# Graph layer and top-2 expert layer on one core: expert biases read in place, first batch in halves, landed counts read earlier

### Which function is being tuned?

```python
B, N, D, H, E, K = 8, 1024, 128, 512, 8, 2

def gnn(x, adj, eps, W1, b1, rms_w, W2, b2):
    agg = eps * x + einsum('bnm,bmd->bnd', adj, x)
    h = silu(rmsnorm(agg @ W1 + b1, rms_w))
    return h @ W2 + b2

def experts(x, Wg, bg, W1, b1, W2, b2):
    scores = einsum('bsd,ed->bse', x, Wg) + bg
    top_s, top_i = top_k(scores, K)
    probs = softmax(top_s)
    combine = sum(probs[..., None] * one_hot(top_i, E), axis=-2)
    out = 0
    for e in range(E):
        h = relu(x @ W1[e].T + b1[e])
        out += combine[..., e:e+1] * (h @ W2[e].T + b2[e])
    return out

x = x + gnn(layernorm(x), adj, ...)
x = x + experts(layernorm(x), ...)
```

### Which lines change?

- The biases are a tensor of their own and stay where they are. ScalarE and VectorE read the tile's expert number from the table into a register, once per tile each, and address the biases by it. The per-tile weight copy carries 512 KB instead of 578 KB, and its three waits for the readers of the biases are gone.
- The first batch's x comes as two halves with semaphores of their own; its statistics, its factors and the adjacency product take the first half as soon as it is ready. The first adjacency group also comes as two halves. The constants are split into three loads: epsilon with the gate weights (issued by ScalarE), the rest without W2, and W2. The second batch's x now comes before the second adjacency group. The seven stores of padding rows move from before group 2 to groups 6 to 12.
- The landed counts of two of the three kinds are read at tiles 50 and 52 instead of at tile 70 and after the tiles. (`EARLY` is 44, `NTILE` is 71.)

```diff
-    return columns_of((("W1", H), ("b1", H), ("W2", H // P * D), ("b2", D), ("bg", E), ("rms", H // P), ("Wg", E),
+    return columns_of((("W1", H), ("b1", H), ("b2", D), ("bg", E), ("rms", H // P), ("W2", H // P * D), ("Wg", E),
                        ("eps", 1)))
...
-        expert_w = sb("expert_w", [P, E, WROW], FP32R)
-        W1e = expert_w[:, :, 0:2 * H].rearrange("p e (s h) -> p e s h", s=2)
-        biases = expert_w[:, :, 2 * H:WROW].bitcast(FP32)
-
-        wcur = [sb(f"wcur{i}", [P, WROW], FP32R)[:, :] for i in range(3)]
-        wcur += [sb("wcur3", [P, WROW], FP32R)[:, :]]
+        expert_w = sb("expert_w", [P, E, 2 * H], FP32R)
+        W1e = expert_w[:, :, :].rearrange("p e (s h) -> p e s h", s=2)
+        biases = sb("biases", [P, E, BROW])
+
+        wcur = [sb(f"wcur{i}", [P, 2 * H], FP32R)[:, :] for i in range(4)]
         xe_split = sb("xe_split", [P, 2, 2, TILE], FP32R)
...
+        def expert_of(eng, t):
+
+            of, n = place_in_tables(t)
+            return eng.value_load(of[n:n + 1, 0:1], min_val=0, max_val=E - 1)
+
+        def biases_of(expert, cols):
+            return biases[:, bass.ds(expert, 1), cols].rearrange("p o w -> p (o w)")
+
         def place_in_tables(t):
...
-            sp.dma_start(x_all[:, 0:TPB, :], x_t[:, 0]).then_inc(s_x0, 16)
-            sp.dma_start(consts[:, :], consts_in[:, :]).then_inc(s_const, 16)
-            load_group(0)
+            sp.dma_start(x_all[:, 0:GT, :], x_t[:, 0, 0:GT]).then_inc(s_x0, 16)
+            sp.dma_start(x_all[:, GT:TPB, :], x_t[:, 0, GT:TPB]).then_inc(s_x0b, 16)
+            sp.dma_start(adj_in[0][:, 0:GT, :], adjT[0][:, 0:GT, :]).then_inc(s_head, 16)
+            sp.wait_ge(s_x0, 16)
+            sp.dma_start(adj_in[0][:, GT:TPB, :], adjT[0][:, GT:TPB, :]).then_inc(s_adj[0], 16)
+            sp.dma_start(consts[:, 0:W2_AT], consts_in[:, 0:W2_AT]).then_inc(s_const, 16)
+            sp.dma_start(x_all[:, TPB:2 * TPB, :], x_t[:, 1]).then_inc(s_xs, 16)
             load_group(1)
-            sp.dma_start(x_all[:, TPB:2 * TPB, :], x_t[:, 1]).then_inc(s_xs, 16)
+            sp.dma_start(consts[:, W2_AT:NCONST - 1 - E], consts_in[:, W2_AT:NCONST - 1 - E]).then_inc(s_W2, 16)
             sp.dma_start(x_all[:, 2 * TPB:NT, :].rearrange("p (b t) d -> p b t d", t=TPB), x_t[:, 2:B]).then_inc(s_xr, 16)
             sp.wait_ge(s_made, 1)
-            for n in range(SPARE):
-                r = E * R + n * TILE
-                sp.dma_start(slots[r:r + TILE, :].rearrange("(p j) c -> p j c", j=J),
-                             pad_rows[:, :, :]).then_inc(s_pads, 16)
             for g in range(2, NG):
                 load_group(g)
+                if 6 <= g < 6 + SPARE:
+                    r = E * R + (g - 6) * TILE
+                    sp.dma_start(slots[r:r + TILE, :].rearrange("(p j) c -> p j c", j=J),
+                                 pad_rows[:, :, :]).then_inc(s_pads, 16)
...
             def load_weights(t, k, expert):
                 wait(sp, s_l1, 4 * (t - 3))
-                wait(sp, s_reluA, 2 * (t - 3))
-                wait(sp, s_reluD, 2 * (t - 3))
-                wait(sp, s_yb, t - 3)
                 sp.dma_start(wcur[k].bitcast(FP32),
                              expert_w[:, bass.ds(expert, 1), :].rearrange("p o w -> p (o w)").bitcast(FP32)
...
             def load(t, k):
-                if t == NTILE - 1:
+                if t == EARLY + 6:
                     sp.wait_ge(s_landed, 1)
                     counts.append(landed_counts(0, MIN_LOW))
+                elif t == EARLY + 8:
+                    counts.append(landed_counts(2, MIN_LOW))
                 if 30 <= t < 30 + E and t % 2 == 0:
...
             results_landed(counts[0])
             for n in range(NCH):
                 sp.dma_start(low_part_in[n], parts_t[:, 0, n * CH:(n + 1) * CH, :]).then_inc(s_low[n], 16)
-            of_half = landed_counts(2, MIN_LOW)
             for k in range(4):
                 sp.wait_ge(s_W1cur[k], 16 * ((NTILE + 3 - k) // 4))
-            results_landed(of_half)
+            results_landed(counts[1])
             load_high(range(FIRST_HALF))
             of_all = landed_counts(1, MIN_REAL)
             results_landed(of_all)
...
...
             def step(g, par, b):
                 def M(m):
                     if m == 0:
-                        pe.wait_ge(s_xn, 2 * b + 2)
+                        pe.wait_ge(s_xn, 2 * b + 1)
                         pe.wait_ge(s_epsadd, g + 1)
                         wait(pe, s_agg, g - 1)
+                    elif m == GT:
+                        pe.wait_ge(s_xn, 2 * b + 2)
+                        if g == 0:
+                            pe.wait_ge(s_adj[0], 16)
                     ins = pe.matmul(ps_agg[par][:, :], xn[b % 2][:, m, :], adj_in[par][:, m, :],
                                     start=(m == 0), stop=(m == TPB - 1))
                     if m == TPB - 1:
...
                         pe.wait_ge(s_const, 16)
+                        pe.wait_ge(s_eps, 16)
+                        pe.wait_ge(s_W2, 16)
                     second_layer(g - 1, (0, 1))
...
+            act.dma_start(consts[:, NCONST - 1 - E:NCONST], consts_in[:, NCONST - 1 - E:NCONST]).then_inc(s_eps, 16)
...
             def normalise(b, half):
-                if half == 0:
+                if b == 0 and half == 0:
+                    act.wait_ge(s_rs1a, 1)
+                elif b == 0:
+                    act.wait_ge(s_rs1, 1)
+                elif half == 0:
                     act.wait_ge(s_rs1, b + 1)
...
+            act.wait_ge(s_early, 1)
+            act.wait_ge(s_fb, 16)
+
             def tile(t, k):
+                if t == FIRST + 1:
+                    act.wait_ge(s_early, 2)
+                elif t == EARLY + 1:
+                    act.wait_ge(s_table, 1)
+                if live(t, 1):
+                    expert = expert_of(act, t - 1)
                 if 5 <= t < 9:
                     last_sigmoid(t - 5)
                 if live(t, 0):
...
                         act.wait_ge(s_l1, 4 * u + c + 1)
                         wait(act, s_l2, u - 1)
                         act.activation(hT[ku % 2][:, c, :], ps_1[c][:, 0:TILE], ACT.Relu,
-                                       bias=bcur[ku][:, CB1 + c:CB1 + c + 1]).then_inc(s_reluA, 1)
+                                       bias=biases_of(expert, slice(CB1 + c, CB1 + c + 1))).then_inc(s_reluA, 1)
                 if t == 2:
                     scale_hidden(last)
                 elif t == 3:
...
 
         @block.gpsimd
...
-            pool.wait_ge(s_const, 16)
+            pool.wait_ge(s_eps, 16)
...
-            def ln1_factors():
-
-                order.link(pool.tensor_tensor(ve1[:, :], mv1[:, :, 1], ln_eps[:, :], ALU.add))
-                order.link(pool.tensor_tensor(rstd1[:, :], ve1[:, :], minus_half[:, :], ALU.pow))
-                order.link(pool.tensor_tensor(ve1[:, :], mv1[:, :, 0], rstd1[:, :], ALU.mult))
-                pool.tensor_tensor(shift1[:, :], zeros[:, :], ve1[:, :], ALU.subtract).then_inc(s_rs1, 1)
+            def ln1_factors(ts, s_done):
+
+                order.link(pool.tensor_tensor(ve1[:, ts], mv1[:, ts, 1], ln_eps[:, ts], ALU.add))
+                order.link(pool.tensor_tensor(rstd1[:, ts], ve1[:, ts], minus_half[:, ts], ALU.pow))
+                order.link(pool.tensor_tensor(ve1[:, ts], mv1[:, ts, 0], rstd1[:, ts], ALU.mult))
+                pool.tensor_tensor(shift1[:, ts], zeros[:, ts], ve1[:, ts], ALU.subtract).then_inc(s_done, 1)
...
+            pool.wait_ge(s_mv1a, 1)
+            ln1_factors(slice(0, GT), s_rs1a)
             pool.wait_ge(s_mv1, 1)
-            ln1_factors()
+            ln1_factors(slice(GT, TPB), s_rs1)
...
-            def ln1_aggregate(b):
-                for j in range(TPB):
+            def ln1_aggregate(tiles, s_done):
+                for j in tiles:
                     ins = dve.bn_aggr(mv1[:, j, :], st1[:, j, :])
-                ins.then_inc(s_mv1, 1)
+                ins.then_inc(s_done, 1)
 
             dve.wait_ge(s_x0, 16)
             ln1_stats(0, 0)
+            ln1_aggregate(range(GT), s_mv1a)
+            dve.wait_ge(s_x0b, 16)
             ln1_stats(0, 1)
-            ln1_aggregate(0)
+            ln1_aggregate(range(GT, TPB), s_mv1)
             dve.wait_ge(s_made, 1)
...
-                dve.wait_ge(s_adj[par], 16 * (g // 2) + 16)
                 if g == 0:
+                    dve.wait_ge(s_head, 16)
                     dve.wait_ge(s_epsid, 1)
+                else:
+                    dve.wait_ge(s_adj[par], 16 * (g // 2) + 16)
                 for j in range(GT):
...
+                expert_before = expert_now[0]
+                if t == FIRST + 1:
+                    dve.wait_ge(s_early, 2)
+                elif t == EARLY + 1:
+                    dve.wait_ge(s_table, 1)
+                if live(t, 1):
+                    expert = expert_of(dve, t - 1)
+                    expert_now[0] = expert
                 if 5 <= t < 9:
...
```

(37 more changed lines are left out.)

### What did one profiled run look like?

The page is one execution under the profiler, slowest core; times in us unless marked ns, Lnnn a source line. Parts: engine busy times, 40 slices in busy tenths (PEclk is TensorE's granted clock), DMA queues, the critical chain, the costliest instruction groups (busy, mean ns, idle before and its releaser), DMA issues.

```text
span 566.6 us, 13046 instructions
## 1 busy us (share of the span) xinstructions
PE 527.9 (93%) x3642; PEld 439.2 (78%) x3642; DVE 358.5 (63%) x1202; ACT 289.9 (51%) x779; POOL 409.0 (72%) x667
## 2 busy tenths in 40 slices
PE   0999999999999999999999999999999999999961
PEld 0477766677756777567799999999899999999930
DVE  2558696896968879868867457744444444444464
ACT  3355654556655564644665455555445555555401
POOL 5223878787887878878876588888778677677640
PEclk9999999999999999999999999999999999999998
DMA  8999334544335454364155476777777666766798
GB/s 360 349 397 387 97 136 161 183 177 147 111 136 183 176 179 122 104 250 156 46 177 205 183 249 243 260 270 249 267 253 263 256 251 239 253 235 235 256 413 360
DMA packets 40518, 127.17 MB, mean 224 GB/s; under 512 B 7775, under 2 KB 19808, under 8 KB 38272
## 3 DMA queue, kind: packets, MB, share of 16 engines
q1 hardware_dynamic: 31232, 108.88, 52.7%
q0 software_dynamic: 8640, 16.93, 9.0%
q10 hardware_dynamic: 576, 0.53, 0.3%
HBM read 61.19 MB, written 24.02 MB: 150 GB/s over the span
## 4 chain that ended last, share of the span: by engine, by line
PE 51%; POOL 15%; DMA 10%; issue 8%; ACT 6%; SPq 5%; DVE 3%; POOLq 0%; ACTq 0%; DVEq 0%
PE ps_y L680 12%; POOL slots L942 7%; PE ps_y L548 6%; PE ps_agg L570 5%; PE ps_g L680 5%; POOL x_all L935 3%; ACT hn L741 3%; DMA adj_in<-slots 3%; DMA x_all<-in_x 3%; PE ps_t L561 2%; PE ps_agg L649 2%; PE ps_agg L650 2%; PE ps_h L653 2%; PE ps_h L649 2%; PE ps_agg L653 2%
## 5 line engine op out<-in xcount | busy, mean ns | idle before, releaser
L1009 POOL DMA_INDIRECT parts<-adj_in x142 | 139.6, 983 | 60.6 <-ACT adj_in L847 36.7
L942 POOL DMA_INDIRECT slots<-rows,dest x128 | 131.2, 1025 | 22.5 <-issue 21.3
L570 PE MATMUL ps_agg<-adj_in,xn_both 128*128 128x512 f32 x256 | 127.3, 604 | 13.1 <-ACT xn_both L732 12.9
L847 ACT ACTIVATE adj_in<-adj_in,share 128x128 f32<-128x128 f32 x142 | 49.4, 395 | 118.4 <-issue 97.0
L680 PE MATMUL ps_y<-W2e,adj_in 128*128 x768 | 93.8, 275 | 0.0
L680 PEld LDWEIGHTS ps_y<-W2e,adj_in 128*128 128x128 f32 x768 | 89.7, 192 | 0.0
L570 PEld LDWEIGHTS ps_agg<-adj_in,xn_both 128*128 128x128 f32 x256 | 44.6, 193 | 36.1 <-issue 33.5
L1253 DVE TENSOR_TENSOR xe_split<-ps_t,xe_split 128x256 fp32r<-128x256 f32 x71 | 29.9, 423 | 63.5 <-ACT xe_split L804 61.1
L548 PEld LDWEIGHTS ps_y<-consts,siluT 128*128 128x128 f32 x480 | 57.0, 192 | 7.2 <-issue 7.2
L741 ACT ACTIVATE hn<-hb 128x512 f32<-128x512 f32 x64 | 39.7, 620 | 39.8 <-DVE hb L1075 39.8
L548 PE MATMUL ps_y<-consts,siluT 128*128 128x128 f32 x480 | 58.9, 277 | 0.0
(11 more groups left out here) (199 smaller groups left out, 1122.4 us busy)
## 6 DMA issues: line engine op xcount, KB each, us to landing
wcur<-expert_w SPq DMA_DIRECT2D x71, 578.0 KB
adj_in<-in_adjT SPq DMA_DIRECT2D x16, 2048.0 KB, 9.1
adj_in<-slots SPq DMA_DIRECT2D x71, 130.0 KB
expert_w<-parts SPq DMA_DIRECT2D x8, 512.0 KB, 10.9
out<-x_all SPq DMA_DIRECT2D x8, 512.0 KB, 7.0
x_all<-in_x SPq DMA_DIRECT2D x1, 3072.0 KB, 23.4
parts<-adj_in POOLq DMA_INDIRECT x142
expert_w<-in_F1T SPq DMA_DIRECT2D x1, 2048.0 KB, 19.1
```

The costliest lines, as they stand in the source:

```text
L570: ins = pe.matmul(ps_agg[par][:, :], xn[b % 2][:, m, :], adj_in[par][:, m, :], start=(m == 0), stop=(m == TPB - 1))
L847: ins = act.activation(ye[ku][:, j, :], yb[ku % 2][:, j, :], ACT.Copy, scale=share[ku][:, j:j + 1])
L942: pool.indirect_dma_start(out=slots, out_offset=bass.IndirectOffsetOnAxis(ap=dest[q % 2][:, c, j:j + 1], axis=0), in_=rows[q % 2][:, c, j, ...
L1009: pool.indirect_dma_start(out=parts, out_offset=bass.IndirectOffsetOnAxis(ap=goes[u % 8][:, j, :], axis=0), in_=ye[ku][:, j, :], in_offset ...
```

### What were the times without the change?

| what | value |
|---|---|
| time, median of 3 | 569.7 us (568.04 to 570.47) |
| profiled execution's own time | 568.83 us |
| its span in the trace | 566.6 us |
| TensorE matmul busy | 527.9 us (93%) |
| TensorE weight load busy | 439.2 us (78%) |
| VectorE busy | 358.5 us (63%) |
| ScalarE busy | 289.9 us (51%) |
| GpSimd busy | 409.0 us (72%) |
| DMA moved | 127.17 MB, mean 224 GB/s |
| chain that ended last | PE 51%, POOL 15%, DMA 10%, issue 8%, ACT 6%, SPq 5%, DVE 3% |

### What was expected?

The prediction took TensorE to bound the kernel almost everywhere, with gains only where it stands. Start, tile rows and tail summed as 569.7 - 3.8 - 2.2 - 1.2 = 562.5 us, range 559.5 to 566.5.

### What happened to the run time?

New time over old: 0.9864, so faster.

The changed kernel takes 562.4 us (median of 4 runs, 559.8 to 563.3) against 570.1 us for the kernel before (4 runs, 568.0 to 572.1). The ratio is 0.9864 with a 95% interval of 0.9829 to 0.9899: faster by 1.4%. The profiled execution took 561.8 us, with a span of 560.1 us.

What follows compares the result with a forecast made beforehand.

Steps and rivals of the forecast that it cites:

- The first product near 9 us, 3.8 us off the start: Start: halved loads and earlier epsilon bring TensorE's first product from 12.9 to near 9 us; 3.8 us taken off.
- The forecast's four terms: Start, before the first product: about 1.6 us from scalings, 0.7 from factors, 0.9 from statistics, about 1 from epsilon.
- should move by as much: Start, chain behind the second adjacency group: expected to move as much as the first product, with 3.8 us taken off.
- the full DMA engines may give back a part: Start, second adjacency group: DMA engines stay full and may return part of the gain; no size given.
- A register read of about 0.5 us per tile disappears in 1.4 us of slack: Tiles: one added read each on ScalarE and VectorE, about 0.5 us, should hide in 1.4 us before the next layer.
- The rival in the prediction: Early tiles: reads exceed the slack, 0.3 us on 40 tiles, half the start's gain lost; about 576 us, slower 0.05.
- 2.2 us from the tiles' rows: Tiles: of TensorE's 3.2 us of waits for SyncE's rows, moved reads and three removed waits save 2.2 us.
- 1.2 us from the tail: Tail: the earlier start of the final loads gives perhaps 1.2 us more.
- The smaller weight copies gain nothing: Tiles: the smaller per-tile weight copies were expected to bring no gain by themselves.

### Why was the prediction right, and which of its terms were not?

The forecast was 562.5 us, the measurement 562.4 us. The direction and the sum were right, but the sum was right in part by luck: two of its terms were too large by 2.3 us together, one was too small by 1.8 us, and one cause was named wrongly.

**What made the kernel faster.** The main cause is the removal of SyncE's waits in front of each tile's weight copy, which reading the biases in place makes possible. In the kernel before with only the biases read in place, removing the three waits took the time from 574.1 to 565.3 us, where the kernel before took 570.7 us. With one of these waits put back, the one for VectorE's biased result three tiles ago, the changed kernel took 572.3 us against 571.6 us for the kernel before: the whole gain of 1.4% was gone. Of that loss 3.2 us lie at tiles 50 and 52, where the landed counts are now read, and come only together with the wait. SyncE issues a tile's weight copy and the next tile's rows in one order, so rows stood behind a wait that had nothing to do with them. The waits held SyncE's lead over TensorE, from the issue of a tile's rows to their use, to 3.1 us at tile 69 and to 5.0 us at the most from tile 26 on; without them it is 9.3 us at tile 69 and up to 10.0 us. Whatever takes more of SyncE's time than usual (padding stores at tiles 30 to 36, four register reads at tile 70) is then paid from the lead instead of by TensorE. Letting the rows go first in the kernel before, with nothing else changed, gave 566.6 against 570.8 us. The second cause is the start: changed alone it gave 568.3 against 570.7 us. The two alone gain 5.4 and 2.5 us, together 7.9 us, and the whole change gained 7.7 us. The counts read earlier add nothing.

**The first product near 9 us, 3.8 us off the start: half right.** The first product came at 9.01 us, as forecast, but that was a lucky execution: in six traces with this start, and nothing added to it, it came at 9.0 to 10.9 us, 10.5 in the middle. The forecast's four terms add up to 4.2 us, of which 3.8 were taken; two of them can be read off, with GpSimd's power at 1.04 instead of 1.67 us and ScalarE's scalings at 1.65 instead of 3.18 us. And the second group came only 2.7 us sooner (19.12 against 21.79 us), which is what lasted: from there to the first tile both kernels take 255.4 us. The step that failed is that the chain behind the first product "should move by as much"; that the full DMA engines may give back a part was written and not put into the sum. In the kernel before, the second group follows the first nearly without a wait (0.27 us), its adjacency being there. In the changed kernel it waits for its adjacency, on which VectorE could start at 18.1 us. The first group itself also became slower (9.82 against 8.64 us), but that decides nothing: with TensorE warmed up by products of the identity, the first group was done at 17.1 us, and the second still began at 18.84 us. Over nine traces with the new start the second group begins at 18.8 to 21.0 us, against 21.8 to 22.6 us in five with the old one, so 2.2 us, the difference of the means (20.0 and 22.2 us), is the better figure. Another 0.5 us came from where the prediction didn't look: the execution is 2.2 us longer than the traced span in the old start and 1.7 us in the new.

**A register read of about 0.5 us per tile disappears in 1.4 us of slack: right late, wrong early.** The size was about right: the load into the register has a median of 0.35 us on ScalarE and 0.56 us on VectorE. From tile 44 to 69 the tiles take 3.43 us, as before (85.8 against 85.6 us for 25 tiles). Tiles 0 to 24 take 1.65 us longer, where the rows of one tile must be split into high and low parts before TensorE can transpose the next into the same bank. The slack was read from a late tile. Moving the reads behind those parts brought back 0.9 us of it (91.66 against 92.57 us). The rival in the prediction, reads that cost more than the slack on the early tiles, was therefore real, at a seventh of its price of 12 us.

**2.2 us from the tiles' rows: the size fits, the split doesn't.** All waits of TensorE for rows are gone; tile 24 to 44 takes 1.89 us less and tile 44 to 70 takes 0.75 us less. With the early loss of 1.65 us, 1.0 us is left. The last tile's 1.0 us was put down to the counts read earlier. With the counts back at tile 70 and the rest of the change in place, that tile was just as early (3.43 us) and the kernel took 561.9 us. What made the last tile early is SyncE's lead. Read earlier in the kernel before, the counts cost 3.4 us of waits at tiles 50 and 52 and gave a ratio of 1.0021, no gain.

**1.2 us from the tail: mis-sized.** The stretch from the last tile to the end shrank by 3.0 us, and by the same 3.0 us with the biases in place alone. SyncE now issues the low half of the final loads 7.4 us before the last tile begins, instead of 0.9 us, and 4 MB move while TensorE works. Held back until the last tile's rows were transposed, the kernel took 564.8 us and the stretch 34.8 instead of 33.0 us. That accounts for 1.7 of the 3.0 us; the rest was not separated, and its cause stays open.

**"The smaller weight copies gain nothing": right,** as far as the run with the biases in place and the waits kept shows (574.1 us, with no stretch of the tiles shorter than in the kernel before).

In the sum: start -2.7 for -3.8, tiles -1.0 for -2.2, tail -3.0 for -1.2, together -6.6 of span for -7.2; the medians differ by 7.7 us.

### What carries over to other kernels?

A wait in the order of an engine that issues transfers delays everything behind it: look at what stands behind the wait, and first put the transfers that don't need it ahead, or remove what needs the wait. Look at the lead that the issuing engine has over the engine it feeds, tile by tile: it is what pays for every burst of its own work. An engine's small additions, such as a register read, have to be weighed against the slack of the tile with the least of it, not of a typical one. A piece of sequencer work that is moved to a "quieter" place needs slack there too: here the move brought nothing where there was slack (561.9 us with it undone, 562.4 us with it) and cost 3.4 us of waits where there was none.

### What was not expected of the hardware?

TensorE's clock fell to its half level (1.2 of 2.4 GHz) for short stretches in the middle of the work in some of the traces. From the run with the counts alone, and then from the kernel before at the same place (columns as above, the third from the right is the granted clock):

```profile
95.00:100.00 5.00, 4.12 (x20) 2.50 (x20) 2.45 (x11) 3.00 (x8) 4.43 (x7) 0.91 0.08 27
100.00:105.00 5.00, 5.00 (x34) 4.37 (x33) 2.75 (x14) 4.56 (x10) 4.34 (x9) 0.75 0.35 83
```

```profile
100.00:105.00 5.00, 5.00 (x44) 4.51 (x43) 3.68 (x16) 4.66 (x10) 4.35 (x7) 1.00 0.61 177
```

TensorE did 34 instead of 44 products in the same 5 us. Just before, it had waited 0.52 and 0.36 us, and so had the kernel before, whose clock stayed up. The Trainium skill's page "TensorE: Matmul & The Clock Gate", section "HAM oscillation — how this bites in real kernels", tells of falls behind long waits of TensorE for transfers; no gap here is longer than 0.52 us, so this case's fall isn't of that kind. From the second group to the first tile, two traces with two such stretches take 258.2 and 257.9 us, four traces with one take 256.1 to 257.1 us, and those with none 255.1 to 255.4 us: 0.7 to 1.7 us each. That is as large as most of the single effects here, and is why the stretches of the trace were compared one by one.

Two other falls stand by longer waits. In the run with the counts alone the clock fell at 474.5 us, right behind a wait of 2.3 us, and tile 52 took 5.03 us instead of 3.41. At the end of the changed kernel it fell during the 5.3 us wait for the last loads, which is the kind that section tells of, and the last four products took 3.78 us, where the kernel before took 1.98 us for them at full clock. Whether the kernel would end sooner without that isn't shown.

The landing of the first half of the first adjacency varied, too: VectorE could start on it at 7.3 to 9.8 us in kernels with the same first loads, and the first product, where it didn't wait for both halves, came at 8.8 to 10.9 us.

The Trainium skill's page "DMA: Bandwidth & Descriptors", section "Issuing engines are not separate DMA queues", says that issuing transfers from several engines only saves the time that issuing takes. Here issuing mattered in both ways: SyncE had stretches without a single wait in which it fell behind TensorE (388 to 416 us in the kernel before), and one wait between its transfers cost almost 9 us (ratio 1.0015 to the kernel before, against 0.9864 without it). No run here issued the rows from another engine.
